# Start-up loads spread over queues, more rounds of products added ahead of TensorE, and gathers moved within a quarter

**Profile.** The page is one execution under the profiler, slowest core; times in us unless marked ns, Lnnn a source line. Parts: engine busy times, 40 slices in busy tenths (PEclk is TensorE's granted clock), DMA queues, the critical chain, the costliest instruction groups (busy, mean ns, idle before and its releaser), DMA issues.

```text
span 1260.9 us, 15190 instructions
## 1 busy us (share of the span) xinstructions
PE 1220.4 (97%) x6072; PEld 427.1 (34%) x6072; DVE 947.4 (75%) x872; ACT 84.6 (7%) x137; POOL 747.9 (59%) x751
## 2 busy tenths in 40 slices
PE   2899999999999999999999999999999999999999
PEld 0333333333333333333333333333333333333333
DVE  4477789888746689889864678998884568899960
ACT  0100000000100100000100100000010010000001
POOL 6777677666735656666664465666674465644420
DMA  4333389989955779998965579998995487998840
GB/s 128 94 96 96 84 195 225 257 187 218 213 118 115 169 171 220 212 200 195 224 158 128 134 173 200 217 203 195 207 211 132 106 178 176 205 211 187 187 104 1
DMA packets 76208, 212.11 MB, mean 168 GB/s; under 512 B 20030, under 2 KB 20414, under 8 KB 62186
## 3 DMA queue, kind: packets, MB, share of 16 engines
q0 software_dynamic: 35664, 134.79, 54.9%
q1 hardware_dynamic: 39818, 75.18, 18.8%
q10 hardware_dynamic: 656, 1.16, 0.3%
HBM read 77.88 MB, written 0.01 MB: 62 GB/s over the span
## 4 chain that ended last, share of the span: by engine, by line
PE 92%; DMA 4%; DVE 2%; SPq 1%; issue 1%; ACT 1%; DVEq 0%
PE u L621 52%; PE z_ps L647 20%; PE x_ps L658 6%; PE x_ps L587 4%; DMA w_sb<-in_w_chunks 3%; PE u L616 3%; PE u L658 2%; PE x_ps L664 2%; DVE prod L562 1%; PE x_ps L600 1%; PE u L623 1%; DMA four<-in_ones_four 1%; PE u L718 1%; ACT q_sb L471 0%; PE x_ps L670 0%
## 5 line engine op out<-in xcount | busy, mean ns | idle before, releaser
L562 DVE TENSOR_TENSOR prod<-u,emb_t 128x1024 f32<-128x1024 f32 x720 | 834.2, 1217 | 199.4 <-PE u L623 197.9
L621 PE MATMUL u<-q_sb,w_sb 64*128 64x512 f32 x1520 | 729.8, 609 | 12.9 <-ACT q_sb L471 6.9
L623 PE MATMUL u<-q_sb,w_sb 64*128 64x512 f32 x1520 | 730.4, 609 | 0.0
L434 POOL DMA_INDIRECT nat<-in_tbl,ids_sb x624 | 609.0, 976 | 193.4 <-issue 188.8
L621 PEld LDWEIGHTS u<-q_sb,w_sb 64*128 64x128 f32 x1520 | 258.6, 186 | 423.1 <-issue 246.0
L647 PE MATMUL z_ps<-prod,four 128*32 128x512 f32 x1952 | 272.1, 600 | 1.5 <-DVE prod L573 1.5
L623 PEld LDWEIGHTS u<-q_sb,w_sb 64*128 64x128 f32 x1520 | 258.5, 186 | 0.0
L451 POOL DMA_DIRECT2D prod<-prod x109 | 106.0, 973 | 240.6 <-DVE prod L562 231.4
L647 PEld LDWEIGHTS z_ps<-prod,four 128*32 128x32 f32 x1952 | 52.7, 108 | 170.2 <-issue 100.4
L471 ACT ACTIVATE q_sb<-x_ps 128x512 f32<-128x512 f32 x80 | 47.9, 599 | 625.8 <-PE x_ps L587 562.5
L658 PE MATMUL x_ps<-z_t,w_sb 128*128 128x512 f32 x168 | 78.5, 607 | 0.0
(11 more groups left out here) (27 smaller groups left out, 182.2 us busy)
## 6 DMA issues: line engine op xcount, KB each, us to landing
prod<-prod POOLq DMA_DIRECT2D x109, 1024.0 KB, 9.2
w_sb<-in_w_chunks SPq DMA_DIRECT2D x160, 320.0 KB
emb_t<-q_sb SPq DMA_DIRECT2D x288, 64.0 KB
nat<-in_tbl,ids_sb POOLq DMA_INDIRECT x624
w_sb<-in_w SPq DMA_DIRECT2D x7, 256.0 KB
h<-in_tbl ACTq DMA_DIRECT2D x4, 250.0 KB
w_sb<-in_ids_first SPq DMA_DIRECT2D x4, 250.0 KB
w_sb<-in_w SPq DMA_DIRECT2D x1, 512.0 KB
```

The costliest lines, as they stand in the source:

```text
L434: nc.gpsimd.indirect_dma_start(out=nat[:, g % NAT_SLOTS, b, f, :], out_offset=None, in_=tables[2 * p + f], in_offset=bass.IndirectOffsetOn ...
L562: nc.vector.tensor_tensor(prod[:, slot, :, :], u[:, j % U_SLOTS, :, :], emb_t[:, g, half:half + 1, :].to_broadcast([P, 2, QB]), ALU.mult). ...
L621: nc.tensor.matmul(u[:, j % U_SLOTS, 0, :], w[0:E, :], q_sb[0:E, q_slot(t, p), :], start=True, stop=True)
L623: nc.tensor.matmul(u[:, j % U_SLOTS, 1, :], w[E:P, :], q_sb[E:P, q_slot(t, p), :], start=True, stop=True).then_inc(u_ready, 1)
```

**Old kernel.**

- time, median of 3 runs: 1263.84 us (1262.11 to 1269.02)
- profiled execution, its time and its span: 1262.73 us, 1260.9 us
- TensorE matmul (PE) busy: 1220.4 us
- VectorE (DVE) busy: 947.4 us
- GpSimd (POOL) busy: 747.9 us
- transfers of adding DMA issues (L451): 109
- rounds added by GpSimd (two instructions each, L455): 7

**Reference program.**

```python
e = jnp.stack([tbl_0[ids[:, 0]], ..., tbl_39[ids[:, 39]]], axis=1)   # (2048, 40, 64), float32
p = e[:, rowidx]                                    # all 780 pairs of fields
q = e[:, colidx]
z = jnp.einsum('bie,fie,bif->bi', p, param, q)      # param (64, 780, 64)
h = jnp.concatenate([z, dense_ctx], axis=1)         # (2048, 796)
h = jnp.maximum(h @ W_top1 + b_top1, 0.0)           # 796 -> 512
h = jnp.maximum(h @ W_top2 + b_top2, 0.0)           # 512 -> 256
y = h @ W_top3                                      # 256 -> 1
```

**Change tried.**

- **Start.** The first ids are spread to 128 partitions in `z_t` and no longer to 125 in `w1_sb`; the first tables, loaded on ScalarE's queue, are cut into 112 and 13 partitions; the first weights go ahead of the constants; the other ids and `w1` come at other jobs; TensorE waits for the constants only at the first transpose.
- **Adding.** In the first quarter rounds are added ahead from START[5] (job 50) and no longer from START[6] (job 72). In the later quarters VectorE adds the first six rounds, at the places of the next first-layer pieces, and DMA the four after them. Of the third rounds (`i % 3 == 2`), which TensorE summed unadded, GpSimd adds every second one, in the last quarter all but one. It adds the first half of a round at the second job. In all, 32 more rounds are added ahead: 7, 9, 9 and 7 in the four quarters. DMA adds 103 rounds (109 before), GpSimd 27 (7), VectorE 18 (0).
- **Gathers.** `nat` has eight slots; the gathers of a quarter lie closer together, most of them from job -14 to job 40. `y_row` moves into `h2`, and `small` takes part of `h1` as before.

```diff
-NAT_SLOTS = 7
+NAT_SLOTS = 8
-W1_POSITION = 110
+W1_POSITION = 12
...
 def added_by(t, r):
     first, jobs, _ = ROUNDS[r]
-    if jobs != 4 or t == 0 and first < START[6] or t == QUARTERS - 1 and first >= JOBS - 13:
+    if jobs != 4 or t == 0 and first < START[5] or t == QUARTERS - 1 and first >= JOBS - 13:
         return None
+    if t > 0 and first < START[4]:
+        return "vector"
+    if t > 0 and first < START[5]:
+        return "dma"
     i = [m for m in range(len(ROUNDS)) if ROUNDS[m][1] == 4].index(r)
     if i % 3 == 2:
-        return "pool" if t == QUARTERS - 1 and first > START[7] - 3 else None
+        last = t == QUARTERS - 1
+        return "pool" if last or (i // 3) % 2 == 0 and (t > 0 or first >= START[7]) else None
     return "dma"
...
+GATHER_JOBS = [-126 + 16 * p for p in range(7)] + [-14, -7, 0, 4, 8, 12, 16, 20, 27, 33, 40, 50, 62]
 def gather_position(t, p, n):
     if t == 0:
-        return 0 if p < 2 * NAT_SLOTS else START[6] - 16 + 8 * (p - 2 * NAT_SLOTS) + n
-    if p < NAT_SLOTS:
-        return t * JOBS - 95 + (23 * p + 23 * n // 8) // 2
-    if p < 16:
-        return t * JOBS - 13 + 8 * (p - NAT_SLOTS) + n
-    return t * JOBS + 60 + (23 * (p - 16) + 23 * n // 8) // 2
+        if p < 13:
+            return 0
+        return 46 + n if p == 13 else START[6] - 16 + 8 * (p - 14) + n
+    if t == 1 and p < 7:
+        return JOBS - 102 + (100 * p + 100 * n // 8) // 8
+    first, last = GATHER_JOBS[p], GATHER_JOBS[p + 1] if p < PAIRS - 1 else JOBS + GATHER_JOBS[0]
+    return t * JOBS + first + (last - first) * n // 8
...
+def place_vector_additions():
+    pieces = [h1_position(0, m, part) - JOBS for m in range(H1 // P) for part in range(2)]
+    out = {}
+    for t, r in FOLD_VECTOR:
+        at = min(n for n in pieces if n > ROUND_JOBS[t, r][-1] and (t, n) not in out)
+        out[t, at] = r
+    return out
...
-        small = h1[0:PICK_ROWS, :, :].rearrange("p f (k e) -> p f k e", e=E)
-        ids_spread = w1_sb[0:PICK_ROWS, 0:2 * PICKED, :].bitcast(I32)
+        small = h1[0:PICK_ROWS, 0:2 * PICKED, :].rearrange("p f (k e) -> p f k e", e=E)
+        ids_spread = z_t[:, 0:2 * PICKED, :].bitcast(I32)
...
             for i in range(2 * PICKED):
-                sp.dma_start(ids_spread[:, i, :], ids_first[i:i + 1, :].to_broadcast([PICK_ROWS, QB])
+                sp.dma_start(ids_spread[:, i, :], ids_first[i:i + 1, :].to_broadcast([P, QB])
                              ).then_inc(ids_spread_loaded[i], DMA)
+            load_w(0)
             sp.dma_start(ident[:], identity).then_inc(consts_loaded, DMA)
...
+            def add_pair(fold, k):
+                low, high = (t * JOBS + m for m in ROUND_JOBS[fold][2 * k:2 * k + 2])
+                pool.wait_ge(prod_ready, high + 1)
+                return nc.gpsimd.tensor_tensor(prod[:, PROD_SLOT[low], :, :], prod[:, PROD_SLOT[low], :, :],
+                                               prod[:, PROD_SLOT[high], :, :], ALU.add)
...
+            act.dma_start(pick_rows_sb[:], pick_rows).then_inc(pick_rows_loaded, DMA)
             for i in range(2 * PICKED):
-                act.dma_start(small[:, i, :, :].rearrange("p k e -> p (k e)"),
-                              tables[i].rearrange("(p k) e -> p (k e)", k=PICKS)).then_inc(small_loaded[i], DMA)
+                table = tables[i].rearrange("(p k) e -> p (k e)", k=PICKS)
+                for rows in (slice(0, PICK_PART), slice(PICK_PART, PICK_ROWS)):
+                    act.dma_start(small[rows, i, :, :].rearrange("p k e -> p (k e)"), table[rows, :]
+                                  ).then_inc(small_loaded[i], DMA)
...
+                if (t, n) in VECTOR_ADDS:
+                    fold = t, VECTOR_ADDS[t, n]
+                    low, high = (PROD_SLOT[t * JOBS + m] for m in ROUND_JOBS[fold][:2])
+                    dve.wait_ge(prod_ready, t * JOBS + ROUND_JOBS[fold][-1] + 1)
+                    nc.vector.tensor_tensor(prod[:, low:low + 2, :, :], prod[:, low:low + 2, :, :],
+                                            prod[:, high:high + 2, :, :], ALU.add).then_inc(vector_folded, 1)
...
+                if g == PICKED:
+                    pe.wait_ge(consts_loaded, 3 * DMA)
...
-            pe.wait_ge(consts_loaded, 3 * DMA)
```

More of the change, by code:

```diff
@@ L34 @@
 PICKS = SMALL // PICK_ROWS
+PICK_PART = 112
 JOB_LIST = []
@@ L162, in added_by @@
     first, jobs, _ = ROUNDS[r]
-    if jobs != 4 or t == 0 and first < START[6] or t == QUARTERS - 1 and first >= JOBS - 13:
+    if jobs != 4 or t == 0 and first < START[5] or t == QUARTERS - 1 and first >= JOBS - 13:
         return None
+    if t > 0 and first < START[4]:
+        return "vector"
+    if t > 0 and first < START[5]:
+        return "dma"
     i = [m for m in range(len(ROUNDS)) if ROUNDS[m][1] == 4].index(r)
     if i % 3 == 2:
-        return "pool" if t == QUARTERS - 1 and first > START[7] - 3 else None
+        last = t == QUARTERS - 1
+        return "pool" if last or (i // 3) % 2 == 0 and (t > 0 or first >= START[7]) else None
     return "dma"
+HALF_END = {(t, jobs[1]): r for (t, r), jobs in ROUND_JOBS.items() if len(jobs) == 4}
 ROUND_END = {(t, jobs[-1]): r for (t, r), jobs in ROUND_JOBS.items() if len(jobs) == 4}
-FOLD_DMA, FOLD_POOL = {}, {}
+FOLD_DMA, FOLD_POOL, FOLD_VECTOR = {}, {}, {}
 for _t, _n in sorted(ROUND_END):
@@ L179 @@
         FOLD_POOL[_t, _r] = len(FOLD_POOL)
+    elif added_by(_t, _r) == "vector":
+        FOLD_VECTOR[_t, _r] = len(FOLD_VECTOR)
 def place_products():
@@ L206, in pair_position @@
     if t == 0:
-        return first_of_pair(t, p) if G < BY_PAIR else START[G] - 6 + 3 * h
+        if p < PICKED:
+            return first_of_pair(t, p)
+        return first_of_pair(t, p) - 1 if G < BY_PAIR else START[G] - 4 + 4 * h
     if p < 10:
@@ L230, in sum_position @@
         return min(s for s in START if s >= end) - 1
-    if t == 0 and end <= START[6]:
+    if t == 0 and end <= START[5]:
         return end - 1 + EARLY_LAG
@@ L245, in y_position @@
     return (t + 1) * JOBS + 56
+def place_vector_additions():
[5 more added lines that the diff above has]
+    return out
+VECTOR_ADDS = place_vector_additions()
 def build(nc, tables, ids, ids_first, pick_rows, w_chunks, w1, b1, w2, b2, w3, dense_t, identity, ones_two, ones_four, out):
@@ L269, in build @@
         h2 = sb("h2", [P, H2 // P, QB])
-        y_row = sb("y_row", [1, QB])
         w1_sb = sb("w1_sb", [P, KT, H1])
@@ L279, in build @@
         pick_rows_sb = sb("pick_rows_sb", [PICK_ROWS, PICKS])
-        small = h1[0:PICK_ROWS, :, :].rearrange("p f (k e) -> p f k e", e=E)
-        ids_spread = w1_sb[0:PICK_ROWS, 0:2 * PICKED, :].bitcast(I32)
+        y_row = h2[0:1, 0, :]
+        small = h1[0:PICK_ROWS, 0:2 * PICKED, :].rearrange("p f (k e) -> p f k e", e=E)
+        ids_spread = z_t[:, 0:2 * PICKED, :].bitcast(I32)
         picks = prod[0:PICK_ROWS, PROD_SLOTS - PICKED * PICKS:, :, :]
@@ L307, in build @@
         pool_folded = sem("pool_folded")
+        vector_folded = sem("vector_folded")
         summed = sem("summed")
@@ L394, in _ @@
             sp.dma_start(ids_sb[:, 0, :], ids[:, 0, :]).then_inc(ids_loaded, DMA)
-            sp.dma_start(pick_rows_sb[:], pick_rows).then_inc(pick_rows_loaded, DMA)
             for i in range(2 * PICKED):
-                sp.dma_start(ids_spread[:, i, :], ids_first[i:i + 1, :].to_broadcast([PICK_ROWS, QB])
+                sp.dma_start(ids_spread[:, i, :], ids_first[i:i + 1, :].to_broadcast([P, QB])
                              ).then_inc(ids_spread_loaded[i], DMA)
+            load_w(0)
             sp.dma_start(ident[:], identity).then_inc(consts_loaded, DMA)
@@ L401, in _ @@
             sp.dma_start(four[:], ones_four).then_inc(consts_loaded, DMA)
-            for g in range(W_SLOTS):
+            for g in range(1, W_SLOTS):
                 load_w(g)
-            sp.dma_start(ids_sb[:, 1:, :], ids[:, 1:, :]).then_inc(ids_rest_loaded, DMA)
             for j in range(END):
@@ L407, in _ @@
                     spread_pair(t, p)
[L409 to L413, removed]
+                if j == START[2]:
+                    sp.dma_start(ids_sb[:, 1:, :], ids[:, 1:, :]).then_inc(ids_rest_loaded, DMA)
+                if W1_POSITION <= j < W1_POSITION + 3 * KT and (j - W1_POSITION) % 3 == 0:
+                    k = (j - W1_POSITION) // 3
                     sp.dma_start(w1_sb[:, k, :], w1[:, k, :]).then_inc(mlp_weights_loaded, DMA)
-                if j == W1_POSITION + 4 * KT:
+                if j == W1_POSITION + 3 * KT:
                     sp.dma_start(w2_sb[:], w2).then_inc(mlp_weights_loaded, DMA)
@@ L446, in _ @@
                 fold = t, ROUND_END.get((t, n))
-                if fold in FOLD_DMA or fold in FOLD_POOL:
+                if fold in FOLD_DMA:
                     pool.wait_ge(prod_ready, j + 1)
                     low, high = (PROD_SLOT[t * JOBS + m] for m in ROUND_JOBS[fold][:2])
-                if fold in FOLD_DMA:
```

(24 more changed lines are left out.)

**Estimate beforehand.** The prediction took TensorE, busy 1220.4 of 1260.9 us, as the bound: 1263.8 - 27.5 (matmuls) - 12 (start) + 2 (GpSimd risk) = 1226 us, between 1209 and 1246 us in 8 cases of 10.

**Outcome.** The kernel now needs 0.51% less time.

The kernel after takes 1258.83 us (median of 7 runs, 1255.91 to 1259.6) against 1264.82 us before (7 runs); the ratio is 0.9949, with a 95% interval of 0.9928 to 0.997. The prediction said 1226 us, so five sixths of the gain it counted did not come. In the two profiled executions the span falls from 1260.9 to 1257.0 us.

The account below looks back on a forecast made before the run.

Parts of the forecast that it names:

- The matmul saved: Sums on TensorE: 32 more rounds added ahead, each 1.06 us in place of 1.92, remove 27.5 us, all on the path.
- The step that failed first: VectorE's 18 additions fall where first-layer matmuls leave it idle, so nothing was counted for them.
- The risk: GpSimd's 40 more additions, 94 us, in order with close gathers: late gathers or additions may stop TensorE; 2 us taken off.
- The prediction's strongest rival: GpSimd's queue falls behind each quarter; TensorE waits 15 us in each of four, about 1285 us; slower by over 0.5%: 0.07.
- The start: Loads on more queues, constants behind: one-hot rows some 8 us earlier, contractions near 25 us instead of 41.18; 12 us kept.
- 12 of 16 us kept: Of the start's shift of about 16 us, 12 us stays, since TensorE would wait for gather pairs 4 to 8.
- gathers at 10 us for eight: Jobs 8 to 40: a gather takes 0.976 us and about 0.3 us before the next, so TensorE waits for pairs.

**Why the prediction was wrong.**

**The matmul saved was right.** The prediction took 32 x 0.86 = 27.5 us for sums of rounds that are added ahead. An added sum still takes 1.07 us and an unadded one 1.93, there are 256 matmul instructions fewer, and with VectorE's additions cut to 64 columns the kernel took 1238.4 us. From job 18 to the end the profiled execution after is only 2.9 us shorter than the one before; with the 20.6 us lost in three places, told next, and a net 2.8 us lost in the first quarter added back, it is some 26 us, so nearly all of the saving is there.

**The step that failed first: that VectorE's 18 additions cost nothing, since they fall where VectorE is idle.** The prediction looked only at the engine that does the work. They cost GpSimd time: beside each, one gather takes 1.9 to 2.8 us in place of 0.94, 8.8 us a quarter. GpSimd had no such slack where the change packs the gathers of ten pairs into 54 jobs and puts two additions of 2.4 us ahead of them. So it issued the accumulating DMA of the round that ends at job 35 at 414.6 us, 16.4 us behind the last product (0.3 us before the change); TensorE stood 5.0 us for it and ran the next matmuls at a granted clock of 0.50 at first. That is 6.6 to 7.1 us in each of three quarters, 20.6 us. This late queue is the main cause of the small gain. With VectorE's additions cut to 64 columns the issue was 7.7 us behind, the three waits were gone and the kernel took 1238.4 us, against 1258.83. With the gathers of the later quarters back in their old places the issue was 0.3 us behind, the waits were gone as well, and it took 1245.09 us, with the additions all there. With either part taken away the DMA came in time; together they made the queue late.

**The risk was named, but mis-sized by ten.** That late gathers or additions of GpSimd may stop TensorE was in the prediction, priced at 2 us in its sum; it cost more than 20. The prediction's strongest rival, a queue of GpSimd that falls behind in each quarter, had this mechanism right, but at 15 us in each of the four, where 6.6 to 7.1 us in three and a net 2.8 us in the first were measured. The 2 us were set against the busy time of the whole span, about 842 us busy of 1226 us (865.5 measured), where a mean shows slack. The stretch ahead of the wait had none: from 328 to 414 us gathers stand 0.3 us apart without a break. And GpSimd's own additions, on which the risk was built, were the smaller part: with all 54 cut to 64 columns, the 40 new ones among them, the kernel took 1246.6 us, 12 us less, against 20.4 us less with VectorE's 18 cut. The two do not add, since each shortens the same waits.

**The start was the other step that failed: 12 of 16 us kept, about 1 us kept.** The contractions did begin at 26.25 us, 14.9 us earlier, close to the 25 us forecast. But TensorE then waited 11.4 us for the gathers of the pairs that follow, and job 18 came at 71.22 us, 1.0 us earlier than before. With TensorE held back until its contractions started at 42.08 us, the kernel took 1257.9 us, the same within the noise. The prediction saw that gathers at 10 us for eight would bind here, but took them to flow without a break. They did not: the earlier loads let VectorE write its one-hot rows in one row of 12.4 us, and a gather stood 9.19 us until that row ended; before, one stood 4.84 us. With the one-hot rows cut to 64 columns no gather was held, job 18 came at 63.03 us, 9.2 us earlier than before the change, and the kernel took 1251.18 us. So without the hold most of the 12 us would have stayed.

**What is left.** Cutting VectorE's additions gave 20.4 us and cutting its one-hot rows 7.7 us, 28 of the 33 us between the measured 1258.83 and the forecast 1226 us if the two add; no run had both edits. Counted in the two profiled executions, the sum closes: some 26 us saved in matmuls and 1.0 us at the start, less 20.6 us and a net 2.8 us lost behind GpSimd's queue, give the 3.9 us by which the span fell. The 2.8 us were not isolated by a run. They come from a wait of 5.0 us near 205 us in the first quarter for a DMA that was issued 10 us behind its product: jobs 113 to 128 took 27.89 us in place of 21.33, of which 3.8 us came back in the next 17 jobs.

**What the two engines share.** Beside VectorE's additions, both inputs from SBUF, a gather took up to 2.78 us; beside its products, one input from PSUM, 0.94 us. The Trainium skill, in "GPSIMD Engine Reference", section "Key points", says that GpSimd shares its SBUF interfaces with VectorE, with contention when VectorE runs in a two-port mode or with two inputs from SBUF. By that rule the trace agrees for the additions; which mode the one-hot rows ran in, no run here shows. The prediction counted no cost for either.

**What to carry to other kernels.**

When work moves to an idle engine, ask what it does to the engine that shares the memory with it, and what stands behind in that engine's queue. For an engine that issues transfers in order, add up its load in the stretch ahead of each deadline, stretched by what runs beside it, and not over the span. And before counting a shorter start, find the next thing that limits the first jobs: an early engine that waits for the second input gains nothing.

**What the runs showed of the hardware.**

- The issue of an indirect gather, usually 0.94 us on GpSimd, took 1.89 to 2.78 us beside an addition by VectorE of two float32 tiles in SBUF (2.28 us). Each of the 18 such gathers ended 0.81 or 0.82 us behind its addition's end, as if most of its work had stood until then.
- A row of one-hot instructions with hardly a gap (31 in 12.36 us, both sides in SBUF) held one gather for 9.19 us, to within 0.2 us of the row's end, while two gathers earlier in the same row took 1.28 and 1.29 us. How long a gather stands there differs: in four of the five traced kernels with these rows and these loads it was 8.4 to 10.0 us, in the fifth 3.65 us, behind five gathers of 1.24 to 1.28 us, and there job 18 came at 64.81 us. What decides it, no run shows.
- VectorE's products, with one input from PSUM, did not slow gathers: from 328 to 414 us VectorE spent 51.7 us on products, and all gathers but the six beside additions took 0.94 to 0.96 us.
- The wait of TensorE in the second quarter cost more than its length. Behind 5.01 us idle the granted clock was 0.50 from 422 to 424 us (1.2 GHz of its two levels, 1.2 and 2.4 GHz), 0.65 from 424 to 426 and 1.00 again from 426 us; the two groups of matmuls behind the wait took 1.93 and 4.38 us in place of 1.07 and 3.70, so 1.5 us on top.
